# Attention over the values in 32-row by 64-column TensorE tiles, issued between the transposes of queries and keys

## The edit

The attention is no longer over a block-diagonal `bd`: for each head and each sample, a matmul with the 32 rows of that sample takes `v_sb` (32 x 64) and `pT` (32 x 32), and writes to a bank of the scores (`S0 + o`). It comes in two halves, after the transposes 2 and 3. One ScalarE copy takes both banks to `oT`. The attention's entries leave the transposes' ring; scores wait for that copy. Order changes on the other engines as well: VectorE transposes the probabilities after rotary 1 in tile 3 too, and adds the attention of tile 3 ahead of the sums; TensorE does `ffn_down` after the output projection; ScalarE's copies and exponentials move. Semaphores and the zeroing of `bd`, which go with it, are left out below.

```diff
@@ -155,10 +155,7 @@
     for j in range(GT):
         keys += [("qkT", j, f) for f in range(4)]
         if j == 2:
-            keys += [("mean", j, 0)]
-        keys += [("av", j, 0), ("av", j, 1)]
-        if j == 2:
-            keys += [("var", j, 0)]
+            keys += [("mean", j, 0), ("var", j, 0)]
         keys += [("wo", j, 0)]
     return keys
 
...
@@ -716,6 +712,7 @@
 
                     m = it * GT + j - 1
                     pe.wait_ge(s_done, known(m))
+                    pe.wait_ge(oT_done, known(m))
                     pe.wait_ge(x_free[x_ring.bank(("qkT", j, 2))], x_ring.nth(("qkT", j, 2), it))
                     pe.wait_ge(x_free[x_ring.bank(("qkT", j, 3))], x_ring.nth(("qkT", j, 3), it))
                     for odd in range(2):
...
@@ -733,24 +730,28 @@
                                     start=False, stop=True, skip_group_check=True)
                     last.then_inc(scores_done, 1)
 
-                def attend(it, j):
+                def attend(it, j, f):
 
                     m = it * GT + j - 2
-                    pe.wait_ge(bd_done, known(m + 1))
-                    for f in range(2):
-                        b = x_ring.bank(("av", j, f))
-                        pe.wait_ge(x_free[b], x_ring.nth(("av", j, f), it) - 1)
-
-
+                    if f == 0:
+                        pe.wait_ge(pT_done, known(m + 1))
+                        pe.wait_ge(s_done, known(m + 1))
                         pe.wait_ge(const_loaded, 80)
-                        for i in range(4):
+                    else:
+                        pe.wait_ge(av_full, known(m * 4 + 2))
+
+                    for hp in range(HP):
+                        for o in range(2):
+                            t = slice(SEQ * (2 * f + o), SEQ * (2 * f + o + 1))
                             for odd in range(2):
-                                hh = 2 * (4 * f + i) + odd
+                                hh = 2 * hp + odd
+                                at = f * HP * SEQ + SEQ * hp
                                 last = nc.tensor.matmul(
-                                    psum[64 * odd:64 * odd + 64, X0 + b, i * P:(i + 1) * P],
-                                    v_sb[:, (j - 2) % 4, hh * HD:(hh + 1) * HD], bd[:, HP * odd + 4 * f + i, :],
+                                    psum[64 * odd:64 * odd + 64, S0 + o, at:at + SEQ],
+                                    v_sb[t, (j - 2) % 4, hh * HD:(hh + 1) * HD], pT[t, HP * odd + hp, :],
                                     start=True, stop=True)
-                        last.then_inc(x_full[b], 1)
+                            if hp == HP - 1:
+                                last.then_inc(av_full, 1)
 
                 def project_out(it, j):
 
...
@@ -758,10 +759,8 @@
                         pe.wait_ge(wout_loaded, known((((it * GT + j - 2) >> 5) + 1) * 16))
                     b = x_ring.bank(("wo", j, 0))
                     pe.wait_ge(x_free[b], x_ring.nth(("wo", j, 0), it) - 1)
+                    pe.wait_ge(oT_done, known(it * GT + j - 1))
                     for hp in range(HP):
-                        if hp % 4 == 0:
-                            key = ("av", j, hp // 4)
-                            pe.wait_ge(x_free[x_ring.bank(key)], x_ring.nth(key, it))
                         last = nc.tensor.matmul(psum[:, X0 + b, 0:TILE], wout_sb[:, hp, :], oT[:, hp, :],
                                                 start=hp == 0, stop=hp == HP - 1)
                     last.then_inc(x_full[b], 1)
...
@@ -814,25 +813,28 @@
 
                 def turn(it):
                     for j in range(GT):
-                        for c in range(6):
+                        for c in range(4):
                             if has_front(it):
                                 project(it, j, c)
-                            if c < 4 and has_cd(it, j):
+                            if has_cd(it, j):
                                 transpose_qk(it, j, c)
-                        if j == 2 and has_ffn(it):
-                            mean_x(it)
+                            if j == 2 and c == 3 and has_ffn(it):
+                                mean_x(it)
+                            if c >= 2 and has_ef(it, j):
+                                attend(it, j, c - 2)
+                        for c in (4, 5):
+                            if has_front(it):
+                                project(it, j, c)
                         if j == 3 and has_ffn(it):
                             ffn_up(it, j)
                         if has_cd(it, j):
                             score(it, j)
-                        if has_ef(it, j):
-                            attend(it, j)
-                        if j == 3 and has_ffn(it):
-                            ffn_down(it, j)
                         if j == 2 and has_ffn(it):
                             mean_square(it)
                         if has_ef(it, j):
                             project_out(it, j)
+                        if j == 3 and has_ffn(it):
+                            ffn_down(it, j)
 
                 pe.wait_ge(zeroed, 1)
                 turn(0)
...
@@ -859,23 +861,10 @@
                     act.wait_ge(a_full[b], a_ring.nth(("qkv", j, c), it))
                     nc.scalar.activation(sq[:, c, :], psum[:, b, :], ACT.Square).then_inc(sq_done, 1)
 
-                def block_diagonal(it, j):
-
-                    m = it * GT + j - 2
-                    act.wait_ge(pT_done, known(m + 1))
-                    if isinstance(it, int) and m == 0:
-                        act.wait_ge(pads_zeroed, 1)
-                    for b in range(TB):
-                        t = slice(SEQ * b, SEQ * b + SEQ)
-                        last = nc.scalar.copy(bd[t, :, t], pT[t, :, :])
-                    last.then_inc(bd_done, 1)
-
-                def values(it, j):
-                    for c in (4, 5):
-                        b = a_ring.bank(("qkv", j, c))
-                        act.wait_ge(a_full[b], a_ring.nth(("qkv", j, c), it))
-                        nc.scalar.copy(v_sb[:, j, (c - 4) * 512:(c - 3) * 512],
-                                       psum[:, b, :]).then_inc(a_free[b], 1)
+                def values(it, j, c):
+                    b = a_ring.bank(("qkv", j, c))
+                    act.wait_ge(a_full[b], a_ring.nth(("qkv", j, c), it))
+                    nc.scalar.copy(v_sb[:, j, (c - 4) * 512:(c - 3) * 512], psum[:, b, :]).then_inc(a_free[b], 1)
 
                 def take_qkT(it, j, f):
                     m = it * GT + j - 1
...
@@ -895,12 +884,19 @@
                     act.wait_ge(act_norm, known(n + 1))
                     nc.scalar.activation(y0[:, j % 2, :], lns[:, :], ACT.Exp, scale=-0.5).then_inc(y0_done, 1)
 
-                def take_oT(it, j, halves):
-                    for f in halves:
-                        b = x_ring.bank(("av", j, f))
-                        act.wait_ge(x_full[b], x_ring.nth(("av", j, f), it))
-                        nc.scalar.copy(oT[:, 4 * f:4 * f + 4, :], psum[:, X0 + b, :].rearrange(
-                            "p (i t) -> p i t", t=TILE)).then_inc(x_free[b], 1)
+                def take_oT(it, j):
+                    m = it * GT + j - 2
+                    act.wait_ge(av_full, known(m * 4 + 4))
+                    nc.scalar.copy(oT[:, :, :].rearrange("p h (f o t) -> p o f h t", o=2, t=SEQ),
+                                   psum[:, S0:S0 + 2, :].rearrange("p o (f h t) -> p o f h t", f=2, t=SEQ)
+                                   ).then_inc(oT_done, 1)
+
+                def deviation(it):
+                    b = x_ring.bank(("var", 2, 0))
+                    act.wait_ge(x_full[b], x_ring.nth(("var", 2, 0), it))
+                    nc.scalar.activation(lnv[:, :], psum[:, X0 + b, :], ACT.Ln, bias=eps[:, :]).then_inc(x_free[b], 1)
+                    act.wait_ge(x_free[b], x_ring.nth(("var", 2, 0), it))
+                    nc.scalar.activation(rstd[:, :], lnv[:, :], ACT.Exp, scale=-0.5).then_inc(rstd_done, 1)
 
                 def exponentials(it, j):
                     m = it * GT + j - 1
...
@@ -916,10 +912,11 @@
                                 take_qkT(it, j, c)
                         if has_front(it):
                             square(it, j, 3)
-                        if j < 3 and has_ef(it, j):
-                            block_diagonal(it, j)
+                        if has_ef(it, j):
+                            take_oT(it, j)
                         if has_front(it):
-                            values(it, j)
+                            values(it, j, 4)
+                            values(it, j, 5)
                         if j == 3 and has_ffn(it):
                             for c in range(3):
                                 w = FC[c][1]
...
@@ -929,13 +926,9 @@
                                                      bias=lp[0:w, PBG + c:PBG + c + 1]
                                                      ).then_inc(a_free[b], 1)
```

(33 more changed lines are left out.)

## The computation

```python
def attn_layer(x, Wqkv, qs, ksc, Wo):              # 16 heads of 64, windows of 32 tokens
    q, k, v = jnp.split(x @ Wqkv, 3, -1)           # 128 -> 3 * 1024
    q, k = l2norm(q) * qs, l2norm(k) * ksc         # then rotary tables on q and k
    out = local_attention(q, k, v)                 # softmax(8 q k^T, causal) @ v
    return out @ Wo
for i in range(6):
    x = attn_layer(shift_tokens(x), Wqkv[i], q_scale[i], k_scale[i], Wo[i]) + x
    x = ffn_layer(shift_tokens(x), ln_g[i], ln_b[i], W1[i], b1[i], W2[i], b2[i]) + x
```

## Where the time went without the edit

| | before |
|---|---|
| time, median of 3 runs | 3515.28 us (3515.05 to 3520.2) |
| profiled execution, its own time | 3506.28 us |
| its span | 3504.5 us |
| mean granted TensorE clock | 0.989 |
| busy: TensorE / weight loads | 3051.1 us (87%) / 2356.3 us (67%) |
| busy: VectorE | 3090.2 us (88%) |
| busy: ScalarE / GpSimd | 2367.5 us (68%) / 2023.4 us (58%) |
| block-diagonal copies on ScalarE (L870) | 768 of 613 ns, 470.9 us |
| attention matmuls (L749), their weight loads | 6144 records, 393.3 us and 334.7 us |
| idle on TensorE before them, by ScalarE's `bd` | 101.8 us of 118.8 us |

### Profiler output for the unedited kernel

One profiled execution on the slowest core, in us unless ns is written; L12 is line 12 of the kernel. 1 busy time (PEld: TensorE's weight loads), 2 busy tenths in 40 slices (PEclk: granted clock), 3 DMA queues, 4 the chain that ended last, 5 costly groups with the idle time before them and its releaser, 6 DMA issues. The chain is left out here.

```text
span 3504.5 us, 110995 instructions
## 1 busy us (share of the span) xinstructions
PE 3051.1 (87%) x43488; PEld 2356.3 (67%) x43488; DVE 3090.2 (88%) x5343; ACT 2367.5 (68%) x4346; POOL 2023.4 (58%) x1429
## 2 busy tenths in 40 slices
PE   8999788888888888888888888888888888888886
PEld 6777566666666666666666666666666666666664
DVE  6666898999998999999999989989989999999995
ACT  4444576776776776777767777767767777677774
POOL 2222565665665665666656666666666666666662
PEclk9999799999999999999999999999999999999998
DMA  3000000000000000000000000000000000000000
GB/s 107 0 0 0 23 1 2 1 1 2 31 1 2 1 1 1 31 0 1 1 1 1 31 1 1 1 1 7 25 1 1 2 1 7 4 1 1 2 1 25
DMA packets 8836, 28.23 MB, mean 8 GB/s; under 512 B 1310, under 2 KB 3100, under 8 KB 7708
## 3 DMA queue, kind: packets, MB, share of 16 engines
q1 hardware_dynamic: 8172, 24.23, 2.0%
q10 hardware_dynamic: 432, 0.26, 0.0%
HBM read 22.39 MB, written 2.10 MB: 7 GB/s over the span
## 5 line engine op out<-in xcount | busy, mean ns | idle before, releaser
L983 POOL TENSOR_TENSOR rcos<-rcos,rsin 128x512 f32<-128x512 f32 x768 | 987.8, 1308 | 736.2 <-DVE rsin L1059 736.2
L1002 POOL TENSOR_TENSOR rcos<-rcos,rn 128x1024 f32<-128x1024 f32 x384 | 748.0, 1969 | 311.2 <-DVE rn L1087 311.2
L860 ACT ACTIVATE sq<-psum 128x512 f32<-128x512 f32 x768 | 458.8, 597 | 266.8 <-PE psum L698 238.2
L1059 DVE TENSOR_TENSOR rcos<-psum,tab 128x512 f32<-128x512 f32 x768 | 524.0, 682 | 93.2 <-ACT sq L860 88.5
L696 PE MATMUL psum<-wqkv_hi,xs_hi 128*128 128x512 f32 x1152 | 542.3, 471 | 55.8 <-issue 40.8
L711 PE MATMUL psum<-ident_sb,rcos 128*128 128x128 f32 x3072 | 473.5, 277 | 111.0 <-DVE x L1114 80.4
L711 PEld LDWEIGHTS psum<-ident_sb,rcos 128*128 128x128 f32 x3072 | 373.8, 141 | 260.8 <-DVE x L1114 103.2
L1059 DVE TENSOR_TENSOR rsin<-psum,tab 128x512 f32<-128x512 f32 x768 | 521.9, 680 | 0.0
L749 PE MATMUL psum<-bd,v_sb 128*64 128x128 f32 x6144 | 393.3, 278 | 118.8 <-ACT bd L870 101.8
L870 ACT COPY bd<-pT 32x512 f32<-32x512 f32 x768 | 470.9, 613 | 13.3 <-DVE pT L1048 6.0
L765 PEld LDWEIGHTS psum<-oT,wout_sb 128*128 128x128 f32 x3072 | 362.6, 192 | 166.9 <-ACT oT L902 145.1
(11 more groups left out here) (115 smaller groups left out, 5341.2 us busy)
## 6 DMA issues: line engine op xcount, KB each, us to landing
wqkv_sb<-wqkv_dram SPq DMA_DIRECT2D x6, 1536.0 KB, 7.5
wout_sb<-wout_dram SPq DMA_DIRECT2D x6, 512.0 KB, 3.8
out_dram<-xin SPq DMA_DIRECT2D x8, 256.0 KB, 2.0
w_sb<-w_dram SPq DMA_DIRECT2D x6, 341.0 KB, 7.7
xin<-xT_in_dram SPq DMA_DIRECT2D x1, 1792.0 KB, 9.8
w_raw<-wi_dram SPq DMA_DIRECT2D x5, 256.0 KB, 2.6
w_raw<-wo_dram SPq DMA_DIRECT2D x5, 256.0 KB, 2.9
w_sb<-w_dram SPq DMA_DIRECT2D x6, 128.0 KB
```

The costliest lines, as they stand in the source:

```text
L860: nc.scalar.activation(sq[:, c, :], psum[:, b, :], ACT.Square).then_inc(sq_done, 1)
L983: last = nc.gpsimd.tensor_tensor(c[:, :, own], c[:, :, own], s[:, :, other], ALU.add)
L1002: nc.gpsimd.tensor_tensor(t, t, rn[:, j % 2, HEADS * qk:HEADS * (qk + 1)].unsqueeze(2).to_broadcast([P, HEADS, HD]), ALU.mult).then_inc(re ...
L1059: last = nc.vector.tensor_tensor(dst.rearrange("p (h e) -> p h e", e=HD), src, tab[:, t:t + 1, :].to_broadcast([P, 8, HD]), ALU.mult)
```

## Measured

The edit cost 13.7% of the run time.

The changed kernel takes 4002.4 us (median of 4 runs, 3981.39 to 4012.55) where the kernel before took 3517.74 us in the same comparison: a ratio of 1.137, 95% interval 1.135 to 1.140, slower by 485 us. That is the forecast direction, at three times the forecast size (163 us), and outside the range.

The account below looks back on a forecast made before the run. The prediction took VectorE to bound the kernel in three of a turn's four tiles. Losses of 3.4 us a turn over 48 turns add 163 us to 3515, giving about 3680 us, range 3590 to 3765.

Parts of the forecast that it names:

- VectorE bounds the kernel before: In three of a turn's four tiles VectorE sets the pace; in tile 0 it runs nearly without a gap.
- the removal of the block-diagonal copies frees little: TensorE's wait for these copies (2.5 us of ScalarE a tile) lay off VectorE's chain, so ending it gains little there.
- The chain: Project 3 waits for pT plus half an attention; square 3 ends at 1730.15, so rotary 3 starts 1.2 us late.
- the prediction's four terms: VectorE's losses a turn: 1.2 us each in tiles 0 and 1, 0.3 in tile 2, 0.5 in tile 3.
- Half an attention at 0.85 us: TensorE's time for half the new attention ahead of project 3: 0.65 to 1.1 us, 0.85 likeliest.
- the gain that was forecast at the turn's end from a shorter attention: At the turn's end VectorE waits 0.73 us for TensorE; a shorter attention and the removed wait would gain there.
- The pace of the scores' 32-column tiles: 128 score records took 1.29 us; at that pace half the new attention would take 0.65 us, the lower bound.
- Together 3.4 us: Total loss forecast for a turn, over four tiles and the turn's end; times 48 turns, 163 us.
- the four stalls of VectorE: Late rotary steps in tiles 0 to 3 of a turn: 1.2, 1.2, 0.3 and 0.5 us lost.
- 0.2 us at the turn's end: Net loss there: feed-forward matmuls start later behind held project 3, and ffn_down follows the output projection, against some gains.
- The route to a faster kernel: Tail's TensorE wait vanishes, halves cost 0.5 us, stalls shorten to half a microsecond: 1 us gained a turn, 3465 us; faster 0.10.

## Looking back

### Why the prediction was right in direction and wrong in size

The main cause is the order. TensorE takes its work in program order, and the first half of the attention, which waits for the transposed probabilities from VectorE, was put ahead of the fourth projection. With both halves moved behind the fourth transpose, and all else of the change kept, the kernel took 3560.4 us instead of 4002.4: 442 of the 485 us. This is the hold. With attention matmuls over all 128 rows, whose output mixes the four samples, the same move is worth 407 us. The hold costs in two ways: VectorE waits for the fourth square, and TensorE's pause lowers its granted clock. The new order is not the only place where the new form is dear: put alone in the old place, behind the scores, it made the kernel 4144.3 us at a clock of 0.841, with 193.0 us of stops in TensorE's issue. The old block-diagonal form in the new order was not run.

- **VectorE bounds the kernel before, and the removal of the block-diagonal copies frees little: right.** ScalarE lost 450 us of work, and even with the order undone the kernel was 45 us slower than before.
- **The chain: transpose of the probabilities, half an attention, project 3, transpose 3 and its eviction, square 3, rotary 3; 1.2 us late in steps 0 and 1: right.** The trace shows VectorE idle for 1.41 and 1.38 us there, 0.74 in step 2, where 0.3 was forecast, and 0.37 in step 3, where 0.5 was. Its waits for squares rose from 88.5 to 292.2 us, 4.2 us a turn; the prediction's four terms for them make 3.2.
- **Half an attention at 0.85 us: too low, though inside its bounds of 0.65 to 1.1.** From its start to project 3 it is 1.06 us at full clock. Both halves, 2.1 us, are no shorter than the old form's 1.97, so the gain that was forecast at the turn's end from a shorter attention did not exist. The pace of the scores' 32-column tiles (1.29 us for 128 records) did not carry over to tiles of 64 columns.
- **The step that failed: "Together 3.4 us" a turn, the four stalls of VectorE and 0.2 us at the turn's end.** The sum took every TensorE duration from rows at full clock. With the wait for `pT`, mostly 1.1 to 2.4 us, in front of matmuls on 32 rows, the clock fell to half for some 7 us at a time: mean 0.877 instead of 0.989, 987 us of the run at the lower level instead of 77. TensorE, which had been idle for 13% of the time before, then sets the pace: VectorE now waits 109.9 us for the feed-forward (4.9 before, 39.7 with the order undone) and 67.2 us for the guess of the norms. A turn, from one copy of the parameters to the next, grew by 10.7 us on average (64.3 to 74.9), not 3.4.
- **How much of it is the clock.** With five needless products filling the wait the clock was back at 0.964 and the kernel took 3829.7 us, 173 us less, in spite of 130 us of new stops in TensorE's issue. So the clock's share is at least 173 of the 442 us, and about 303 if the new stops had been won as well, which is an estimate and no upper bound. By these two figures the rest, the hold at full clock, is 139 to 269 us, and the 163 us of the prediction lie in it: the missing term is above all the clock.
- **The route to a faster kernel** (no wait for TensorE at the turn's end, half an attention at 0.5 us) did not come: a half costs 1.06 us.

The Trainium skill, "TensorE: Matmul & The Clock Gate", section "What's actually happening", says that there are two states of the clock, that the throttled one is the default and that activity releases it. The trace agrees that there are two levels, 0.50 and 1.00 in its stretches, and that work instead of a pause brings most of the clock back (0.877 to 0.964 with the filled wait).

What stays open: the last 45 us (3560.4 against 3515.4, ratio 1.014). In that run the clock was still at 0.960; whether that, or ScalarE's new order, or the narrow tiles' own time makes the 45 us was not tried. Neither was it separated how much of the clock's fall in the changed kernel belongs to the 32-row tiles: with the order undone, which leaves 72.6 us of the wait, it was 0.960, and with the full wait 0.941 for 128 rows and 0.877 for 32. The 128-row matmuls kept TensorE busy for 857.4 us instead of 550.8, so their higher clock may come from that.

### What to carry to other kernels

A piece that waits for another engine, put into an in-order queue ahead of work that does not need it, holds that work back; if the held work feeds the very engine that is waited for, the delay comes round each iteration. Move it behind all that the waiting engine will ask for next. When a change puts repeated pauses on TensorE (here 1.1 to 2.4 us a tile) next to matmuls that use few of its rows, do not add up its durations at full clock: look at the granted clock by stretch, and test it by filling the pause.

### What the runs showed of the hardware

- Matmuls of 32 rows by 64 columns on 32 moving columns in float32: 64 of them (128 records) take 2.1 us at full clock, 33 ns each, where 64 score matmuls of 64 rows by 32 columns take 1.29 us, 20 ns each. With 128 rows 64 such matmuls take 4.2 us (801.8 us over 192 tiles).
- With pauses of TensorE of mostly 1.1 to 2.4 us a tile beside the 32-row matmuls, the granted clock fell for some 7 us again and again (987 us in all), though not each time: behind 1.63 us in the step 1 tile shown it stayed at 1.00, behind 1.12 us in the step 0 tile it fell.
- Long rows of short matmuls most likely outran TensorE's supply of instructions: 256 records back to back, with the tile form alone in the old place, brought stops without a releaser, 0.96 us in the tile shown, 144 times in 192 tiles (193.0 us, the longest 2.0), and five more products a tile in the changed kernel brought 153.7 us ahead of the scores. Of the first kind all 139 stops behind the first 500 us have a packet of the instruction queue that started between 1.5 us before them and their end; a stretch of that length drawn at random has one in about 4 of 10 cases. The queue carried 575 packets (9.42 MB) in the changed kernel and in all six experiments, and 224 (3.67 MB) before: 351 more, about 7 a turn. The Trainium skill, "Runtime: NRT & Kernel Launch", section "Instruction fetch mechanics", says that an engine's instructions sit in a small memory, 2048 of them for TensorE, refilled in blocks of 16 KiB. The trace agrees with the block (9.42 MB over 575 packets is 16.4 KB); no run here shows the memory's size.
